# A mixture-of-experts stage: silu in place in PSUM, and VectorE in GpSimd's place for the multiplication by the share

## What was changed

ScalarE starts silu when the gate half of the product is done (`g_full`), and writes it over its source in PSUM. VectorE first multiplies the up product by the share into a new SBUF buffer, `gated`, then multiplies silu by `gated` and writes the result over silu in `gu[n][0]`; the high and the low part are taken from there. GpSimd keeps the splits of the weights only. As the gate bank now holds the half's activations until they are split, `pe_up` waits for `hid_ready` where it waited for `hidden_done`. The order on ScalarE, GpSimd and VectorE follows.

```diff
         w_raw = [m.e_w_raw, sb("w_raw1", [PART, EW])[:]]
         w = [m.e_w, sb("w1", [PART, 2, EW], F32R)[:]]
         share = [sb(f"share{i}", [PART, NT * PART]) for i in range(2)]
-        silu = [sb(f"silu{i}", [PART, half]) for i in range(2)]
-        scaled = [sb(f"scaled{i}", [PART, half]) for i in range(2)]
-        hidden = [sb(f"hidden{i}", [PART, half]) for i in range(2)]
+        gated = [sb(f"gated{i}", [PART, half]) for i in range(2)]
         hid = [sb(f"hid{i}", [PART, 2, half], F32R) for i in range(2)]
         final = Norm(m, ctx, "ln_o")
...
         ones_ready = sem("ones_ready")
         up_hi, up_ready = sem("up_hi"), sem("up_ready")
         dn_hi, dn_ready = sem("dn_hi"), sem("dn_ready")
-        gu_full = sem("gu_full")
+        g_full, u_full = sem("g_full"), sem("u_full")
         silu_done = sem("silu_done")
-        scaled_done = sem("scaled_done")
+        gated_done = sem("gated_done")
         hidden_done = sem("hidden_done")
         hid_hi = sem("hid_hi")
         hid_ready = sem("hid_ready")
...
             def load_share(e, par):
-                wait(sp, scaled_done, 2 * (e - 1))
+                wait(sp, gated_done, 2 * (e - 1))
                 row = dram["gates"][bass.ds(e - 1, 1), :].to_broadcast([PART, NT * PART])
                 sp.dma_start(share[par][:], row).then_inc(share_loaded[par], 16)
...
             H = 2 * e + n
             if n == 0:
                 wait(pe, up_ready, e + 1)
-            wait(pe, hidden_done, H - 1)
-            for j in range(2):
+            wait(pe, hid_ready, H - 1)
+            for j, full in enumerate((g_full, u_full)):
                 for c in range(NC):
                     at = (j * NC + c) * FF
                     last = three(nc, gu[n][j], w[par][:, 0, at:at + FF], w[par][:, 1, at:at + FF],
                                  half_tokens(0, c, n), half_tokens(1, c, n), c == 0, c == NC - 1)
+                last.then_inc(full, 1)
                 if between and j == 0:
                     between()
-            last.then_inc(gu_full, 1)
         def pe_down(pe, e, n, par, first=False, end=False):
...
         def act_split_up(act, e, par, k):
             wait(act, w_loaded[par], 16 * 3 * (k + 1))
-            wait(act, gu_full, 2 * (e - 1))
+            wait(act, u_full, 2 * (e - 1))
             nc.scalar.activation(w[par][:, 0, 0:UP], w_raw[par][:, 0:UP], ACT.Copy).then_inc(up_hi, 1)
         def act_split_down(act, e, par):
...
             nc.scalar.activation(w[par][:, 0, UP:EW], w_raw[par][:, UP:EW], ACT.Copy).then_inc(dn_hi, 1)
         def act_silu(act, e, n):
-            H = 2 * e + n
-            wait(act, gu_full, H + 1)
-            wait(act, scaled_done, H - 1)
-            nc.scalar.activation(silu[n][:], gu[n][0], ACT.Silu).then_inc(silu_done, 1)
+            wait(act, g_full, 2 * e + n + 1)
+            nc.scalar.activation(gu[n][0], gu[n][0], ACT.Silu).then_inc(silu_done, 1)
         def act_hidden(act, e, n):
             H = 2 * e + n
             wait(act, hidden_done, H + 1)
             wait(act, down_done, H)
-            nc.scalar.activation(hid[n][:, 0, :], hidden[n][:], ACT.Copy).then_inc(hid_hi, 1)
+            nc.scalar.activation(hid[n][:, 0, :], gu[n][0], ACT.Copy).then_inc(hid_hi, 1)
         def act_expert(act, e, par, k):
             act_silu(act, e, 0)
-            act_hidden(act, e - 1, 1)
-            act_split_down(act, e, par)
             if k is not None:
                 act_split_up(act, e + 1, 1 - par, k)
+            act_split_down(act, e, par)
+            act_hidden(act, e, 0)
             act_silu(act, e, 1)
-            act_hidden(act, e, 0)
+            act_hidden(act, e, 1)
         @block.scalar
         def _(act):
...
                                  ACT.Sigmoid).then_inc(sigmoid_done, 1)
             act_split_up(act, 1, 1, 0)
             act_silu(act, 0, 0)
+            act_hidden(act, 0, 0)
             act.wait_ge(gate_turned, 1)
             for i in range(2):
                 last = nc.scalar.activation(gate_t[:, i * half:(i + 1) * half], m.banks[0:NE, 4 + i, :],
                                             ACT.Copy)
             last.then_inc(gate_copied, 1)
             act_silu(act, 0, 1)
-            act_hidden(act, 0, 0)
+            act_hidden(act, 0, 1)
             with act.Fori(0, NE // 2 - 1) as j:
                 for k in range(2):
                     act_expert(act, 2 * j + 1 + k, 1 - k, j + 1)
             act_expert(act, NE - 1, 1, NE // 2)
             act_expert(act, NE, 0, None)
-            act_hidden(act, NE, 1)
             def output(b):
                 for t in range(NTT * b, NTT * (b + 1)):
...
             nc.gpsimd.tensor_tensor(w[par][:, 1, UP:EW], w_raw[par][:, UP:EW],
                                     w[par][:, 0, UP:EW].bitcast(F32), ALU.subtract).then_inc(dn_ready, 1)
-        def pool_scale(pool, e, n, par):
-            H = 2 * e + n
-            wait(pool, silu_done, H + 1)
-            wait(pool, hidden_done, H - 1)
-            nc.gpsimd.tensor_tensor(scaled[n][:], silu[n][:], share[par][:, n * half:(n + 1) * half],
-                                    ALU.mult).then_inc(scaled_done, 1)
-        def pool_expert(pool, e, par, k, more=True):
-            wait(pool, share_loaded[par], 16 * k)
-            pool_scale(pool, e, 0, par)
-            pool_split_down(pool, e, par)
+        def pool_expert(pool, e, par, more=True):
             if more:
                 pool_split_up(pool, e + 1, 1 - par)
-            pool_scale(pool, e, 1, par)
+            pool_split_down(pool, e, par)
         @block.gpsimd
         def _(pool):
             nc.gpsimd.memset(share[0][:], 1.0).then_inc(ones_ready, 1)
             pool.sem_inc(up_ready, 1)
             pool.sem_inc(dn_ready, 1)
-            pool.wait_ge(ones_ready, 1)
-            pool_scale(pool, 0, 0, 0)
             pool_split_up(pool, 1, 1)
-            pool_scale(pool, 0, 1, 0)
             with pool.Fori(0, NE // 2 - 1) as j:
                 for k in range(2):
-                    pool_expert(pool, 2 * j + 1 + k, 1 - k, j + 1)
-            pool_expert(pool, NE - 1, 1, NE // 2)
-            pool_expert(pool, NE, 0, NE // 2, more=False)
+                    pool_expert(pool, 2 * j + 1 + k, 1 - k)
+            pool_expert(pool, NE - 1, 1)
+            pool_expert(pool, NE, 0, more=False)
             for b in range(NB - 1):
                 pool.wait_ge(ln_done, b + 1)
                 rows = slice(NTT * b, NTT * (b + 1))
...
+        def dve_gate(dve, e, n, par):
+            H = 2 * e + n
+            wait(dve, u_full, H + 1)
+            wait(dve, hidden_done, H - 1)
+            nc.vector.tensor_tensor(gated[n][:], gu[n][1], share[par][:, n * half:(n + 1) * half],
+                                    ALU.mult).then_inc(gated_done, 1)
         def dve_hidden(dve, e, n):
             H = 2 * e + n
-            wait(dve, scaled_done, H + 1)
-            wait(dve, hid_ready, H - 1)
-            nc.vector.tensor_tensor(hidden[n][:], gu[n][1], scaled[n][:], ALU.mult).then_inc(hidden_done, 1)
+            wait(dve, silu_done, H + 1)
+            wait(dve, gated_done, H + 1)
+            nc.vector.tensor_tensor(gu[n][0], gu[n][0], gated[n][:], ALU.mult).then_inc(hidden_done, 1)
         def dve_split(dve, e, n):
             H = 2 * e + n
             wait(dve, hid_hi, H + 1)
-            nc.vector.tensor_tensor(hid[n][:, 1, :], hidden[n][:], hid[n][:, 0, :].bitcast(F32),
+            nc.vector.tensor_tensor(hid[n][:, 1, :], gu[n][0], hid[n][:, 0, :].bitcast(F32),
                                     ALU.subtract).then_inc(hid_ready, 1)
-        def dve_expert(dve, e):
-            dve_hidden(dve, e, 0)
-            dve_split(dve, e - 1, 1)
-            dve_hidden(dve, e, 1)
-            dve_split(dve, e, 0)
+        def dve_expert(dve, e, par, k):
+            if k is None:
+                wait(dve, ones_ready, 1)
+            else:
+                wait(dve, share_loaded[par], 16 * k)
+            for n in range(2):
+                dve_gate(dve, e, n, par)
+                dve_hidden(dve, e, n)
+                dve_split(dve, e, n)
         def dve_route(dve):
...
         @block.vector
         def _(dve):
             dve_route(dve)
-            dve_hidden(dve, 0, 0)
-            dve_hidden(dve, 0, 1)
-            dve_split(dve, 0, 0)
-            with dve.Fori(1, NE + 1) as e:
-                dve_expert(dve, e)
-            dve_split(dve, NE, 1)
+            dve_expert(dve, 0, 0, None)
+            with dve.Fori(0, NE // 2 - 1) as j:
+                for k in range(2):
+                    dve_expert(dve, 2 * j + 1 + k, 1 - k, j + 1)
+            dve_expert(dve, NE - 1, 1, NE // 2)
+            dve_expert(dve, NE, 0, NE // 2)
             def total(b):
```

## What the kernel has to compute

```python
router_scores = jax.nn.sigmoid(t @ Wr)
_, idx = jax.lax.top_k(router_scores + expert_bias[None, :], TOPK)      # TOPK = 8
w = jnp.take_along_axis(router_scores, idx, axis=1)
w = w / jnp.sum(w, axis=-1, keepdims=True)
wfull = jnp.zeros((T, E), jnp.float32).at[jnp.arange(T)[:, None], idx].set(w)
g = jnp.einsum('th,ehi->tei', t, Wg)
u = jnp.einsum('th,ehi->tei', t, Wu)
act = jax.nn.silu(g) * u
moe = jnp.einsum('tei,te,eih->th', act, wfull, Wd)
shared = jax.nn.silu(t @ Wsg) * (t @ Wsu) @ Wsd
return resid + (moe + shared).reshape(B, S, H)
```

## Baseline

| what | number |
|---|---|
| time, median of three runs | 1058.37 us (1055.94 to 1061.75) |
| span of the profiled execution (its time is not recorded apart from it) | 1054.1 us |
| stage from 800 to 1010 us, all experts: TensorE busy, by thirds | 65.84, 66.37 and 65.84 of 70.00 us |
| granted TensorE clock in those thirds | 1.00, 1.00, 1.00 |
| GpSimd busy in those thirds | 35.04, 33.59 and 35.83 of 70.00 us |
| ACT silu, L1746, mean of one | 598 ns |
| GpSimd product with the share, L1811, 128x512, mean of one | 1301 ns |
| VectorE's split, L1854, the one at 803.89 us, while GpSimd works | 1.77 us |
| hand-over from the silu that ends at 801.71 us to GpSimd, which starts at 801.87 | 0.16 us |

### Its profile

One profiled execution on the slowest core, in us unless ns is written; L12 is line 12 of the kernel. 1 busy time (PEld: TensorE's weight loads), 2 busy tenths in 40 slices (PEclk: granted clock), 3 DMA queues, 4 the chain that ended last, 5 costly groups with the idle time before them and its releaser, 6 DMA issues. The chain is left out here.

```text
span 1054.1 us, 21008 instructions
## 1 busy us (share of the span) xinstructions
PE 946.4 (90%) x6296; PEld 833.8 (79%) x6296; DVE 675.7 (64%) x1542; ACT 580.1 (55%) x1571; POOL 477.6 (45%) x428
## 2 busy tenths in 40 slices
PE   3799998478899999999999999987899999999994
PEld 2699998367888888888888888887677778777774
DVE  7356666657888888888888888884343343344435
ACT  4788886545566665666666666554333333333333
POOL 5533333365455545455545444401455444445552
PEclk9899999688999999999999999998999999999997
DMA  5001000200000300030000001000433323333221
GB/s 197 15 2 41 20 21 1 90 22 1 1 21 1 109 20 20 20 109 20 19 0 20 21 20 35 1 1 16 128 93 98 103 93 102 104 104 101 90 87 40
DMA packets 41846, 52.96 MB, mean 50 GB/s; under 512 B 3888, under 2 KB 34224, under 8 KB 41808
## 3 DMA queue, kind: packets, MB, share of 16 engines
q1 hardware_dynamic: 40720, 51.44, 15.0%
q10 hardware_dynamic: 1088, 1.05, 0.3%
HBM read 41.86 MB, written 1.18 MB: 41 GB/s over the span
## 5 line engine op out<-in xcount | busy, mean ns | idle before, releaser
L1849 DVE TENSOR_TENSOR moe_hidden<-banks,moe_scaled 128x512 f32<-128x512 f32 x66 | 45.7, 692 | 183.5 <-POOL moe_scaled L1811 183.5
L1811 POOL TENSOR_TENSOR moe_scaled<-moe_silu,moe_share 128x512 f32<-128x512 f32 x66 | 85.9, 1301 | 159.2 <-ACT moe_silu L1746 150.4
L1255 POOL TENSOR_TENSOR b_sin_part<-b_raw,rope_sb 128x512 f32<-128x512 f32 (+1 forms) x96 | 114.7, 1195 | 93.7 <-ACT b_raw L1211 93.7
L1746 ACT ACTIVATE moe_silu<-banks 128x512 f32<-128x512 f32 x66 | 39.5, 598 | 196.3 <-PE banks L75 196.3
L1266 POOL TENSOR_TENSOR b_q_row<-b_cos_part,b_sin_part 128x512 f32<-128x512 f32 x64 | 82.0, 1281 | 75.8 <-DVE b_cos_part L1230 68.9
L551 ACT ACTIVATE b_prob<-banks,b_negmax 128x128 f32<-128x128 f32 (+1 forms) x256 | 104.5, 426 | 16.9 <-DVE b_negmax L592 16.9
L592 DVE TENSOR_REDUCE b_negmax<-banks 128x1 f32<-128x128 f32 (+1 forms) x256 | 76.6, 351 | 54.4 <-PE banks L488 49.8
L608 DVE TENSOR_SCALAR b_prob<-b_prob,b_rsum 128x128 f32<-128x128 f32 (+1 forms) x256 | 106.5, 477 | 2.3
L617 POOL TENSOR_TENSOR a_prob<-a_prob,a_rsum 128x256 f32<-128x256 f32 x64 | 51.6, 826 | 85.7 <-DVE a_rsum L599 85.7
L73 PE MATMUL banks<-b_w,b_ot 128*128 (+1 forms) x256 | 77.9, 304 | 12.5 <-DVE b_ot L1163 12.5
L488 PE MATMUL banks<-mask,ident 128*128 128x128 bf16 x384 | 88.6, 234 | 0.0
(11 more groups left out here) (227 smaller groups left out, 3238.6 us busy)
## 6 DMA issues: line engine op xcount, KB each, us to landing
moe_share<-gates SPq DMA_DIRECT2D x32, 512.0 KB, 3.7
b_src_t<-act_t SPq DMA_DIRECT2D x13, 512.0 KB, 2.9
b_w_raw<-in_b_wq SPq DMA_DIRECT2D x4, 1024.0 KB, 5.7
b_w_raw<-in_b_wo SPq DMA_DIRECT2D x4, 1024.0 KB, 7.7
a_src_t<-act_t SPq DMA_DIRECT2D x5, 512.0 KB, 2.9
moe_w_raw<-in_wg SPq DMA_DIRECT2D x16, 128.0 KB, 2.2
moe_w_raw<-in_wu SPq DMA_DIRECT2D x16, 128.0 KB, 2.2
moe_w_raw<-in_wd SPq DMA_DIRECT2D x16, 128.0 KB, 2.3
```

Of the source, the lines that this page charges most:

```text
L1255: nc.gpsimd.tensor_tensor(out, x, factor, ALU.mult).then_inc(self.sin_ready, 1)
L1811: nc.gpsimd.tensor_tensor(scaled[n][:], silu[n][:], share[par][:, n * half:(n + 1) * half], ALU.mult).then_inc(scaled_done, 1)
```

## Timing with the edit

The kernel now needs 2.6% less time.

| what | before | after |
|---|---|---|
| time, median of four runs each | 1059.17 us | 1030.63 us |
| span of the profiled execution | 1054.1 us | 1027.0 us |

The ratio is 0.9742 (95% interval 0.9709 to 0.9775): the kernel is faster by 28.5 us in the medians, and by 27.1 us in the two profiled executions.

A forecast was written before the change was run, and what follows sets the result against it. The prediction took TensorE to bound the experts, with one gap in each: 30 periods at 0.76 us are 23 us, plus 1 us from the last half, so 1058.4 - 24 = 1034.5 us, between 1027 and 1046.

The forecast's parts named there:

- TensorE bounds the experts and loses 0.76 us in each: In each expert TensorE has one gap of 0.76 us; closing it over 30 periods gives 23 us.
- The gap lies behind the chain of one half, silu to split: TensorE's gap stands behind VectorE's split of the first half, which waits on a chain that the change shortens.
- The new chain takes 3.3 us, with 5.64 us of room: From the end of up to the finished split about 3.3 us; TensorE has 5.64 us of work, so 2.3 left over.
- VectorE was forecast to need 2.8 us of each 4.2: VectorE's load in the changed kernel: about 2.8 us of each 4.2 us.
- The split falls from 1.22 to 0.7 us with its input in PSUM: VectorE's split averages 1.22 us with both inputs in SBUF; reading PSUM, it was expected to take 0.7.
- GpSimd's 1.30 us leave the path: GpSimd's 1.30 us go from the chain before the split; VectorE gets one more product of 0.69 us.
- The last half gives another 1 us: At the last half the shorter chain gives another 1 us, beside the 23 us of the periods.
- The way to a slower kernel: VectorE's operations held beside GpSimd: All three VectorE operations stretch to 1.77 us, chain about 6.5, each half loses 0.9: about 1090 us; chance of slower 0.05.
- The smaller loss, weights that come late for ScalarE: Weights that arrive late hold up ScalarE, which now splits them ahead of the activations; a smaller loss, no size given.

## Review

### Why the prediction was right, and where its reading was not

The main cause: in the kernel before, TensorE lost 0.67 us in each expert, and 0.1 more in the matmul after the wait, for a split on VectorE: the down product that needs it could start only 4.87 us after the end of an up product, and TensorE had 4.20 us of other work. In the changed kernel a half's split is done 3.05 us after the end of its own up product, and TensorE has 5.66 us of work before it needs it. So the experts run at TensorE's pace: a period of 8.41 us instead of 9.17, 30 times, is 23.0 of the 27.1 us between the two profiled executions. One part of the change is enough for that. In the kernel before, each of these alone closed the gap: the queue order on VectorE and ScalarE (1030.5 us), an earlier silu (1031.3), the product by the share moved to VectorE (1030.7), and, to keep GpSimd off VectorE's split, its weight splits held until that split is done (1034.8). In each of the four the same 30 periods took 252.2 us, as with the whole change, where the kernel before took 275.2. The change with all of them took 1030.6 us, the kernel before 1059.2.

Point by point:

- *TensorE bounds the experts and loses 0.76 us in each.* Right. 30 periods at 0.76 us were forecast as 23 us, and 22.97 us were measured.
- *The gap lies behind the chain of one half, silu to split.* This step misread the rows. The split that TensorE waited for belonged to the second half of the expert before. It stood in VectorE's queue behind the product of the newer half, and came late through that half's silu and GpSimd product. The prediction called it the first half's split, and had no queue order in its sum. So far the right number is luck: the sum came out because the new order was part of the change. With the change but the old order, in a single run, the kernel took 1098.8 us, slower by 41 us than the kernel before.
- *The new chain takes 3.3 us, with 5.64 us of room.* The chain took 3.05 us, as hand-overs from VectorE to ScalarE and back took 0.03 us instead of 0.16. The room was 5.66 us. With 0.7 us added to it the chain took 3.78 us and TensorE still had no gap. VectorE was forecast to need 2.8 us of each 4.2: it was busy for 2.1 (35.08 of 70 us), and with the wait for the high part in between it was taken up from 799.67 to 802.52, 2.85 us.
- *The split falls from 1.22 to 0.7 us with its input in PSUM.* It fell to 0.69, but PSUM is hardly the reason: between 740 and 1010 us only 2 of the changed kernel's 64 splits began while GpSimd was at work, against 29 of 59 before, so the other 62 had nothing to be held by. Nor was it needed for the gain: with silu alone started earlier the split before the down product still took 1.77 us, and the kernel 1031.3 us.
- *GpSimd's 1.30 us leave the path.* True, and not needed either: with the queue order alone changed GpSimd's product stayed, at 1.29 us, and the whole gain was there.
- *The last half gives another 1 us.* This term was too small. The end gave 2.44 us. There TensorE waited 2.03 us for a split in the kernel before and 0.18 in the changed one, and behind that wait the last down product before ran at a granted clock of 0.50 (from 1039.4 to 1041 us; the lower level, 1.2 GHz), where the changed kernel had 1.00. The start of the experts gave 1.34 us that stood in no term, and 0.35 lay ahead of expert 1, 0.25 of them ahead of the shared expert too, where the change does nothing. The total of 24 us was forecast, 28.5 us measured in the medians and 27.1 in the profiled executions.
- *The way to a slower kernel: VectorE's operations held beside GpSimd.* It didn't happen: the three operations took 0.69, 0.70 and 0.69 us on average. The multiplication by the share at 803.99 us took 0.69 us while GpSimd worked from 803.70 to 805.00. The smaller loss, weights that come late for ScalarE, showed only at the start: ScalarE waited 7.6 us for them between 740 and 760 us, and not at all from 760 to 1000.

In the kernel before, the VectorE operation that has both inputs in SBUF, the split, is the one that was held: between 740 and 1010 us it took 1.73 to 1.77 us the 29 times that it began while GpSimd was at work, and 0.68 otherwise. The product with one input in PSUM began 29 times while GpSimd was at work and always took 0.69. The Trainium skill, page "SBUF — State Buffer", section "SBUF: two separate sides", has the shared ports of VectorE and GpSimd as an exclusive lock that a VectorE operation with two SBUF inputs contends for. The traces agree: the split of 0.68 us that found GpSimd at work ended 0.55 us after it and took 1.77 us, and 60 products of the changed kernel with one input in PSUM that began while GpSimd was at work took 0.68 to 0.70.

### What to carry to other kernels

When a trace names the instruction that a busy engine waits for, look up which iteration it belongs to and what stands ahead of it in its own queue; the work to shorten may be that of another iteration. Then compare the path with the work that the waiting engine has meanwhile: here 4.87 against 4.20 us, so that the smallest cut tried, of 1.1 us, was worth all 23 us of the periods, and larger ones or all together no more. A buffer that is reused in place ties the next producer to the last reader, so its queue order has to be checked first: the same in-place kernel took 1030.6 us in one order and 1098.8 in the other.

### What was not expected of the hardware

Contention between VectorE and GpSimd goes both ways: with the product moved to VectorE, in SBUF, GpSimd's 128x256 split, which began 0.10 us after VectorE's, took 1.19 us instead of 0.75, and VectorE's operations kept 0.69. ScalarE was a little faster with PSUM: the high part took 598 ns from there and 624 ns from SBUF, and silu, from PSUM in both cases, 582 ns into PSUM and 598 ns into SBUF.
